# A fused graph layer and mixture-of-experts layer: epsilon and a scale inside ScalarE's root, merged one-hot and place operations, row notes on GpSimd, all weight squares on ScalarE

## The chip, the core and the metric

The kernel runs on one NeuronCore of a Trainium2 chip. Its engines work from queues of their own and meet at semaphores: TensorE (PE, matrix products into PSUM), VectorE (DVE), ScalarE (ACT), GpSimd (POOL) and SyncE (SP, which here only issues transfers). The metric is the device time of one execution in microseconds; lower is better.

## The reference

The input `x` is 64 x 128 tokens of 256 values. A graph layer comes first, then a router that sends each token to two of eight experts.

```
def _layernorm(x, axis=-1, eps=1e-05):
    m = jnp.mean(x, axis=axis, keepdims=True)
    v = jnp.var(x, axis=axis, keepdims=True)
    return (x - m) / jnp.sqrt(v + eps)
...
        logits = xt @ Wg + bg
        top_vals, top_idx = jax.lax.top_k(logits, TOP_K)
        top_probs = jax.nn.softmax(top_vals, axis=-1)
...
            h = jax.nn.silu(xt @ w1) * (xt @ w3)
            return (y + g[:, None] * (h @ w2), None)
...
    x = x + _L0_gnn_ref(_layernorm(x, axis=-1), adj, L0_gnn_weight, L0_gnn_bias)
    x = x + _L0_ffn_ref(_layernorm(x, axis=-1), L0_ffn_Wg, L0_ffn_bg, L0_ffn_W1, L0_ffn_W3, L0_ffn_W2)
```

The graph layer multiplies the tokens of each of the 64 samples by a 128 x 128 normalised adjacency matrix and a 256 x 256 weight and adds a bias.

## The kernel before

The 8192 tokens go through a first phase in 16 groups (n = 0 to 15) of 512, each of four tiles of 128 (G = 4). For a group TensorE forms `z` (adjacency times normalised rows, L1223), ScalarE copies it (`take_z`, L631), TensorE multiplies by the graph weight (`gnn`, L1240), VectorE adds the input (`residual`, L845, `h`) and takes the statistics for the second normalisation. A step later ScalarE writes the upper half of the normalised rows in 16 bits (`high_parts`, L660), GpSimd the lower half (`low_parts`, L488), TensorE turns the rows (L1253) and forms the router's logits (L1271). VectorE's `route` (L867) picks two experts, TensorE counts the tokens before each one (`picks_before`, L1279 to L1285), VectorE's `places` (L906) gives each token its slot, and GpSimd's `scatter` (L491) writes eight blocks of rows, with notes on each token, into a buffer in memory by indirect transfers (L499). `scatter(n)` comes two steps after group n up to step 7, and one step after it in the steps of kind tiles.

Every engine walks the same list of steps, and the order within a step is written out by hand for each engine; nothing is reordered. The kinds are:

- squares (n = 0 to 3) and scales (n = 4): the expert weights arrive, and the squares of those of two experts, six pieces of 128 x 1024, are made in each step for the weights of the step before. ScalarE makes four of the pieces (L673), VectorE two (L1126). TensorE adds them up (`sum_squares`, L1294). In step 4 the sum becomes a power of two (L1148, L1150, ScalarE's root at L728) by which the weights are scaled.
- cut (n = 5 to 7, and part of step 4): each weight is split into two 16-bit halves: the upper by ScalarE (L686), the lower by VectorE (L971) and for one piece of six by GpSimd (L510, L515).
- between steps 7 and 8 VectorE makes the first table of tiles (L1012 to L1031) and routes group 6.
- tiles (n = 8 to 14): two tiles of 256 routed rows go through the experts in each step; last and end (n = 15, 16) finish the groups.

Behind it come the rest of the 71 tiles: up and gate products (L1356), the gated activation, the down product (L1328), and an indirect transfer that adds the rows to the output (L534).

The second table of tiles (L993 to L1006) stands on VectorE behind tile 15; tile 17 can be loaded only when it is there.

The parts that the change touches are these. `stats_of` (L813) gathers mean and variance in four operations (L816) and adds epsilon in one more (L818); ScalarE's `root` (L582, instruction at L585) waits for it. `inverse` (L829) takes the reciprocal (L832), multiplies it for the second normalisation by 2^11 (L834) and makes the shift (L835). In `route` there are two one-hot operations (L883), `picks` (L891), three small operations that write the notes (margin L893, first expert L894, token number L895), and the addition that moves the token numbers to the next group (L900). In `places` two operations (L913) multiply the one-hots by the places. The order around them on VectorE in a step of kind squares, scales or cut:

```
statistics1(n + 1, 1 - par)
if not is_first(n, 2):
    route(n - 2, par)
inverse(n + 1, 0, std1_ready, norm1_ready, 1.0)
...
residual(n, par, range(0, 2))
if not is_first(n, 2):
    places(n - 2, par)
```

## Time and profile before

| | us |
|---|---|
| median of 3 runs | 863.07 (862.66 to 867.12) |
| the profiled execution | 864.95 |
| its span, first to last instruction | 863.2 |
| TensorE busy | 750.2 |
| VectorE busy | 561.3 |
| ScalarE busy | 420.1 |
| GpSimd busy | 421.1 |

A row of the profile in order of time has its start, its duration, engine, line, operation, what it writes and reads, how many like it follow one another, and in brackets the idle time of the engine in front of it with the instruction or transfer that ended it. A group of several has one duration from the first start to the last end. Waits that the profile can't ascribe are called issue. Steps are told by their start, that is by the first `z` product of their group: 73.0 us for step 4, then 92.1, 116.2, 138.7, and 160.6 for step 8.

### The profile page before, as it was taken

The page shows a single profiled execution, that of the slowest core. Times are in us where ns is not written, and L with a number is a line of the kernel's source. Part 1 is how long each engine was busy: PE and PEld are TensorE (multiplying, and loading weights), DVE is VectorE, ACT ScalarE, POOL GpSimd, SP SyncE. Part 2 cuts the span into 40 slices and gives each one's busy share as a digit, 9 for nine tenths or more (in the row PEclk, how much of TensorE's full clock was granted, in tenths as well). Part 3 has the DMA queues.
Part 4 walks back from the last instruction along what each step waited for, and adds up shares of the span by engine and source line. Part 5 has one row for each costly group of instructions (what it writes and reads, how often), then busy time and mean ns, then how long its engine had stood idle before and what let it go on. Part 6 is the DMA issues. An engine that isn't in the chain of part 4 may idle for free. (4 is left out here: it accounts for less than half of the span.)

```text
span 863.2 us, 23445 instructions
## 1 busy us (share of the span) xinstructions
PE 750.2 (87%) x6460; PEld 636.5 (74%) x6461; DVE 561.3 (65%) x2041; ACT 420.1 (49%) x1010; POOL 421.1 (49%) x365
## 2 busy tenths in 40 slices
PE   4688456689999999859699999999999999999992
PEld 3455344467777878748588888888888888888881
DVE  5667798876778777745565655665565556655651
ACT  3657676446566676632334434443444344434431
POOL 2247677537655666666334334433443344334433
PEclk9889676689999999969799999999999999999997
DMA  6983333346355564526454445445544444455433
GB/s 235 331 289 116 99 100 99 99 117 159 91 115 118 128 146 106 93 71 196 66 72 68 55 74 74 67 57 73 74 64 59 74 74 61 62 74 74 61 50 37
DMA packets 149662, 88.08 MB, mean 102 GB/s; under 512 B 100209, under 2 KB 141298, under 8 KB 149618
## 3 DMA queue, kind: packets, MB, share of 16 engines
q1 hardware_dynamic: 122866, 51.08, 25.0%
q0 software_dynamic: 26752, 36.46, 23.3%
q8 instruction: 22, 0.36, 0.2%
q14 instruction: 22, 0.18, 0.1%
HBM read 21.89 MB, written 47.00 MB: 80 GB/s over the span
## 5 line engine op out<-in xcount | busy, mean ns | idle before, releaser
L1356 PE MATMUL bank<-xt,weights 128*128 128x256 f16 x3408 | 391.5, 275 | 8.7 <-DMA xt<-routed 8.2
L1356 PEld LDWEIGHTS bank<-xt,weights 128*128 x3408 | 335.4, 99 | 51.7 <-issue 9.3
L534 POOL DMA_INDIRECT out_dram<-y,target x142 | 222.6, 1568 | 302.8 <-DVE y L1100 260.3
L610 ACT ACTIVATE silu<-bank,silu_scale 128x256 f32<-128x256 f32 x284 | 134.1, 472 | 220.3 <-PE bank L1356 203.2
L1328 PE MATMUL bank<-weights,shared 128*128 x1704 | 197.8, 273 | 0.8 <-DVE shared L1063 0.3
L1328 PEld LDWEIGHTS bank<-weights,shared 128*128 128x128 f16 x1704 | 165.8, 98 | 22.6 <-issue 3.1
L600 ACT CAST shared<-shared 128x256 f16<-128x256 f32 x284 | 113.5, 400 | 93.8 <-DVE shared L1077 93.8
L499 POOL DMA_INDIRECT routed<-rows,slot_index x128 | 130.6, 1020 | 58.2 <-issue 58.2
L1077 DVE SCALAR_TENSOR_TENSOR shared<-bank,up_scale,silu 128x256 f32<-128x256 f32 x284 | 131.7, 481 | 37.4 <-ACT silu L610 34.6
L1063 DVE TENSOR_TENSOR shared<-shared 128x256 f16<-128x256 f32 x284 | 121.6, 428 | 15.5 <-ACT shared L600 1.9
L1057 DVE CAST target<-staged 128x2 uint32<-128x2 int32 x71 | 12.1, 170 | 146.0 <-DMA out_dram<-y,target 146.0
L1240 PE MATMUL bank<-gw_sb,zt 128*128 128x256 f32 x256 | 85.3, 463 | 0.0
L488 POOL TENSOR_TENSOR rows<-xn,rows 128x256 f16<-128x256 f32 x64 | 51.0, 952 | 69.8 <-ACT rows L660 69.6
L1100 DVE TENSOR_SCALAR y<-bank,gate 128x256 f32<-128x256 f32 x142 | 62.1, 479 | 5.4 <-PE bank L1328 5.4
L1240 PEld LDWEIGHTS bank<-gw_sb,zt 128*128 128x128 f32 x256 | 50.5, 219 | 14.5 <-issue 3.3
L1223 PE MATMUL bank<-adj_t,xn 128*128 128x128 f32 x256 | 43.2, 309 | 3.5 <-ACT xn L592 3.5
L1238 PE MATMUL bank<-bias,ones 3*128 3x256 bf16 x64 | 19.3, 302 | 30.9 <-ACT zt L631 25.3
L845 DVE TENSOR_TENSOR h<-bank,xg 128x256 f32<-128x256 f32 x64 | 26.5, 420 | 29.6 <-PE bank L1240 29.6
L1223 PEld LDWEIGHTS bank<-adj_t,xn 128*128 128x128 f32 x256 | 41.1, 221 | 6.2 <-issue 3.6
L1238 PEld LDWEIGHTS bank<-bias,ones 3*128 3x128 bf16 x64 | 5.9, 92 | 45.0 <-ACT zt L631 25.7
L631 ACT COPY zt<-bank 128x256 f32<-128x256 f32 x64 | 22.7, 367 | 31.4 <-PE bank L1223 31.1
L649 ACT ACTIVATE xn<-h,shift,inv_std 128x256 f32<-128x256 f32 x64 | 35.0, 591 | 5.0 <-DVE shift L835 5.0
(143 smaller groups left out, 564.3 us busy)
## 6 DMA issues: line engine op xcount, KB each, us to landing
weights<-in_L_ffn_W_dram SPq DMA_DIRECT2D x24, 512.0 KB, 7.8
xg<-in_x_dram SPq DMA_DIRECT2D x16, 512.0 KB, 5.2
out_dram<-h SPq DMA_DIRECT2D x16, 512.0 KB, 3.5
out_dram<-y,target POOLq DMA_INDIRECT x142
routed<-pad_rows SPq DMA_DIRECT2D x8, 264.0 KB
routed<-rows,slot_index POOLq DMA_INDIRECT x128
xt<-routed SPq DMA_TRANSPOSE x71, 3.8
xr<-routed SPq DMA_DIRECT2D x71, 8.0 KB
```

Source lines behind the costliest of these rows:

```text
L488: nc.gpsimd.tensor_tensor(rows16[:, par, t, D:2 * D], xn2[:, par, t, :], rows16[:, par, t, 0:D], ALU.subtract).then_inc(low_ready, 1)
L499: pool.indirect_dma_start(routed, bass.IndirectOffsetOnAxis(ap=slot_index[:, par, k, t:t + 1], axis=0), rows[:, par, t, :], None).then_inc ...
L534: pool.indirect_dma_start(out, bass.IndirectOffsetOnAxis(ap=target[:, par, c:c + 1], axis=0), y[:, par, c, :], None, compute_op=ALU.add).t ...
L600: nc.scalar.copy(hh[:, par, 0, hc, :], hid[:, hc, :]).then_inc(hid_high, 1)
L610: nc.scalar.activation(silu[:, hc % 2, :], bank[hc][:, 0:TILE], ACT.Silu, scale=silu_scale[:, 0:1]).then_inc(silu_ready, 1)
L1063: nc.vector.tensor_tensor(hh[:, par, 1, hc, :], hid[:, hc, :], hh[:, par, 0, hc, :], ALU.subtract).then_inc(hid_low, 1)
L1077: nc.vector.scalar_tensor_tensor(hid[:, hc, :], bank[hc][:, TILE:2 * TILE], up_scale[:, 0:1], silu[:, hc % 2, :], ALU.mult, ALU.mult).then ...
L1100: scaled = nc.vector.tensor_scalar(y[:, par, c, :], y_bank(i, par, c), gate[:, par, c:c + 1], None, ALU.mult)
L1223: mm = nc.tensor.matmul(bank[t % 2][:, c * P:(c + 1) * P], xn[:, par, t, c * P:(c + 1) * P], adj_t[:, :], start=True, stop=True)
L1240: mm = nc.tensor.matmul(o, zt[:, t % 2, c * P:(c + 1) * P], gw_sb[:, c, :], start=False, stop=(c == KC - 1))
L1328: mm = nc.tensor.matmul(y_bank(i, par, c), hh[:, par, a, hc, c * P:(c + 1) * P], halves[:, bass.ds(w + ((4 + b) * PIECE + hc * D), D)], st ...
L1356: mm = nc.tensor.matmul(bank[hc][:, side * TILE:(side + 1) * TILE], halves[:, bass.ds(w + ((2 * side + a) * PIECE + k * HID + hc * P), P)] ...
```

## The change

Epsilon goes into ScalarE's root as a bias from a small tensor `eps`, and the scale 2^11 of the second normalisation becomes a factor 2^-22 on the variance under that root; VectorE's L818 and L834 go. The root now waits for the four gathering operations themselves. The two one-hot operations become one of twice the size, and so do the two in `places`. The three notes and the token addition go to GpSimd as a function `note`, called at the start of every `scatter`; VectorE's next `route` waits until they are written (`noted`). Two of six weight squares that VectorE made are made by ScalarE, three pieces of each expert in a row.

```diff
-    DVE_LINKS = {"cut": 36, "tiles": 36}
+    VAR_SCALE = (1.0, X_SCALE ** -2)
+
+    DVE_LINKS = {"cut": 23, "tiles": 23}
...
+        eps = sb("eps", [P, 2], F32)
...
+            for which, scale in enumerate(VAR_SCALE):
+                nc.gpsimd.memset(eps[:, which:which + 1], EPS * scale)
...
+            def note(n, par):
+
+                pool.wait_ge(picks_ready, n + 1)
+                if not is_first(n, 2):
+
+                    pool.wait_ge(scattered[par], (n - par) * (8 * TOP * G))
+                if not is_first(n):
+                    pool.wait_ge(token_ready, n)
+                pool.sem_inc(pool_passed)
+                nc.gpsimd.tensor_tensor(rows[:, par, :, MARGIN], top8[:, :, 0], top8[:, :, 1], ALU.subtract)
+                nc.gpsimd.tensor_copy(rows[:, par, :, TOKEN].bitcast(I32), token[:, :])
+                nc.gpsimd.tensor_copy(rows[:, par, :, FIRST], top_index[:, :, 0]).then_inc(noted, 1)
+
+                pool.wait_ge(noted, n + 1)
+                pool.sem_inc(pool_passed)
+                nc.gpsimd.tensor_scalar(token[:, :], token[:, :], G * P, None, ALU.add).then_inc(token_ready, 1)
+
             def scatter(n, par):
 
-
+                note(n, par)
                 pool.wait_ge(low_ready, (n + 1) * G)
                 pool.wait_ge(places_ready, n + 1)
...
             def root(n, which, ready, done):
 
-                act.wait_ge(ready, n + 1)
-                nc.scalar.activation(std[:, which, :], mean_var[:, which, :, 1], ACT.Sqrt).then_inc(done, 1)
+                act.wait_ge(ready, (n + 1) * G)
+                nc.scalar.activation(std[:, which, :], mean_var[:, which, :, 1], ACT.Sqrt,
+                                     bias=eps[:, which:which + 1], scale=VAR_SCALE[which]).then_inc(done, 1)
...
                 take_z(n, 3)
-                square("scales", (0, 1), (1, 0), (1, 1))
+                square("scales", (0, 1), (0, 2), (1, 0), (1, 1), (1, 2))
                 square("squares", (0, 0))
...
-                square("squares", (0, 1))
+                square("squares", (0, 1), (0, 2))
...
                 normalise2(n, par)
-                square("squares", (1, 0), (1, 1))
+                square("squares", (1, 0), (1, 1), (1, 2))
...
             def stats_of(which, ready):
 
                 for t in range(G):
-                    mark(nc.vector.bn_aggr(mean_var[:, which, t, :], stats[:, which, t, :]))
-                steps.wait()
-                nc.vector.tensor_scalar(mean_var[:, which, :, 1], mean_var[:, which, :, 1], EPS, None, ALU.add
-                                        ).then_inc(ready, 1)
+                    nc.vector.bn_aggr(mean_var[:, which, t, :], stats[:, which, t, :]).then_inc(ready, 1)
...
-            def inverse(n, which, std_ready, ready, scale):
+            def inverse(n, which, std_ready, ready):
 
                 dve.wait_ge(std_ready, n + 1)
                 link(nc.vector.reciprocal(inv_std[:, which, :], std[:, which, :]))
-                if scale != 1.0:
-                    link(nc.vector.tensor_scalar(inv_std[:, which, :], inv_std[:, which, :], scale, None, ALU.mult))
...
                 dve.wait_ge(logits_taken, n + 1)
+                if not is_first(n):
+
+                    dve.wait_ge(noted, n)
...
-                for k in range(TOP):
-                    mark(nc.vector.tensor_tensor(onehot[:, k, :, :],
-                                                 expert_no[:, :].unsqueeze(1).to_broadcast([P, G, E]),
-                                                 top_index[:, :, k].unsqueeze(2).to_broadcast([P, G, E]),
-                                                 ALU.is_equal))
-                steps.wait()
-                if not is_first(n, 2):
-
-                    dve.wait_ge(scattered[par], (n - par) * (8 * TOP * G))
+                link(nc.vector.tensor_tensor(
+                    onehot[:, :, :, :], expert_no[:, :].unsqueeze(1).unsqueeze(1).to_broadcast([P, TOP, G, E]),
+                    top_index[:, :, 0:TOP].rearrange("p t k -> p k t").unsqueeze(3).to_broadcast([P, TOP, G, E]),
+                    ALU.is_equal))
...
-                nc.vector.tensor_tensor(rows[:, par, :, MARGIN], top8[:, :, 0], top8[:, :, 1], ALU.subtract)
-                nc.vector.tensor_copy(rows[:, par, :, FIRST], top_index[:, :, 0])
-                mark(nc.vector.tensor_copy(rows[:, par, :, TOKEN].bitcast(I32), token[:, :]))
...
-                mark(nc.vector.tensor_scalar(token[:, :], token[:, :], G * P, None, ALU.add))
...
-                for k in range(TOP):
-                    mark(nc.vector.tensor_tensor(place_of[:, k, :, :], onehot[:, k, :, :], place[:, :, :], ALU.mult))
-                steps.wait()
+                link(nc.vector.tensor_tensor(place_of[:, :, :, :], onehot[:, :, :, :],
+                                             place[:, :, :].unsqueeze(1).to_broadcast([P, TOP, G, E]), ALU.mult))
...
-                    nc.vector.tensor_tensor(squares[:, k, SLOT - PIECE:SLOT], piece, piece, ALU.mult
-                                            ).then_inc(squares_dve, 1)
...
-                    pe.wait_ge(squares_act, (n * PAIR + k + 1) * 2)
-                    pe.wait_ge(squares_dve, n * PAIR + k + 1)
+                    pe.wait_ge(squares_act, (n * PAIR + k + 1) * 3)
```

On VectorE, the start of step 5 before (statistics of group 6, then the route of group 3):

```order
L816 BN_AGGR mean_var<-stats 128x2 x4
L818 TENSOR_SCALAR mean_var<-mean_var 128x4
L870 SCALAR_TENSOR_TENSOR logits<-bank,logit_scale,bg_sb 128x32
L876 MAX top<-logits 128x8 x4
L880 MAX_INDEX top_index<-top,logits 128x8 x4
L883 TENSOR_TENSOR onehot<-expert_no,top_index 128x32 x2
L891 TENSOR_TENSOR picks<-onehot 128x32
L893 TENSOR_TENSOR rows<-top 128x4
L894 CAST rows<-top_index 128x4
L895 COPY rows<-token 128x4
L898 TENSOR_REDUCE picks_sum<-picks 128x8
L900 TENSOR_SCALAR token<-token 128x4
```

The same place now:

```order
L840 BN_AGGR mean_var<-stats 128x2 x4
L889 SCALAR_TENSOR_TENSOR logits<-bank,logit_scale,bg_sb 128x32
L898 MAX top<-logits 128x8 x4
L902 MAX_INDEX top_index<-top,logits 128x8 x4
L904 TENSOR_TENSOR onehot<-expert_no,top_index 128x64
L908 TENSOR_TENSOR picks<-onehot 128x32
L912 TENSOR_REDUCE picks_sum<-picks 128x8
```

The addition of epsilon, one of the one-hot operations, the notes and the token addition are gone from VectorE's row.

On ScalarE in step 4, from the first square to the root of the weights' norm, before:

```order
L673 ACTIVATE shared<-weights 128x1024
L660 CAST rows<-xn 128x256 x2
L631 COPY zt<-bank 128x256
L673 ACTIVATE shared<-weights 128x1024 x3
L592 ACTIVATE xn<-xg,shift,inv_std 128x256 x4
L639 COPY rows_t<-bank 128x1024
L585 ACTIVATE std<-mean_var 128x4
L728 ACTIVATE norm<-norm 128x1
```

And now:

```order
L696 ACTIVATE shared<-weights 128x1024
L683 CAST rows<-xn 128x256 x2
L654 COPY zt<-bank 128x256
L696 ACTIVATE shared<-weights 128x1024 x5
L615 ACTIVATE xn<-xg,shift,inv_std 128x256 x4
L662 COPY rows_t<-bank 128x1024
L607 ACTIVATE std<-mean_var,eps 128x4
L752 ACTIVATE norm<-norm 128x1
```

Two more squares stand in front of the normalisation, the copy of the turned rows and the root.

On GpSimd from the last cut of step 7 through step 8 (the low parts of group 7, the scatters of groups 6 and 7, the first adds to the output), before:

```order
L515 TENSOR_TENSOR weights<-weights 128x1024
L488 TENSOR_TENSOR rows<-xn,rows 128x256 x4
L499 DMA routed<-rows,slot_index 67840x264 x16
L534 DMA out_dram<-y,target 8448x256 x2
L488 TENSOR_TENSOR rows<-xn,rows 128x256 x4
```

And now, from the low parts to the adds:

```order
L493 TENSOR_TENSOR rows<-xn,rows 128x256 x4
L505 TENSOR_TENSOR rows<-top 128x4
L506 COPY rows<-token 128x4
L507 CAST rows<-top_index 128x4
L511 TENSOR_SCALAR token<-token 128x4
L521 DMA routed<-rows,slot_index 67840x264 x8
L505 TENSOR_TENSOR rows<-top 128x4
L506 COPY rows<-token 128x4
L507 CAST rows<-top_index 128x4
L511 TENSOR_SCALAR token<-token 128x4
L521 DMA routed<-rows,slot_index 67840x264 x8
L556 DMA out_dram<-y,target 8448x256 x2
```

Four small operations stand in front of each group's eight transfers.

## Rows read from the trace of the kernel before

**Rows 1.** Windows: stretch, length, busy of PE, PEld, DVE, ACT, POOL; clock, DMA, GB/s.

```profile
92.10:116.20 24.10, 13.56 (x86) 10.20 (x84) 20.12 (x67) 17.64 (x29) 14.47 (x14) 0.65 0.21 68
116.20:138.70 22.50, 12.25 (x86) 8.98 (x83) 20.03 (x61) 13.96 (x26) 16.74 (x16) 0.76 0.31 100
138.70:160.60 21.90, 15.25 (x90) 11.26 (x87) 18.88 (x61) 14.10 (x26) 16.45 (x15) 0.63 0.32 104
...
416.90:863.00 446.10, 429.62 (x3912) 383.52 (x3912) 257.10 (x812) 176.70 (x486) 175.02 (x112) 0.98 0.46 65
```

**Rows 2.** Waits of PE, 89 to 180 us: waiting line, waited for, total, times, longest.

```profile
PE bank L1238 <- ACT zt L631: 18.1, 4, 8.0
PE bank L1279 <- DVE picks L891: 7.7, 3, 4.3
PE bank L1238 <- DVE h L845: 5.4, 4, 1.8
```

**Rows 3.** Timeline of DVE in step 6: start, duration, instruction.

```profile
122.89 2.20 DVE L818 TENSOR_SCALAR mean_var<-mean_var 128x4 f32<-128x4 f32 x1
...
126.59 1.45 DVE L883 TENSOR_TENSOR onehot<-expert_no,top_index 128x32 f32<-128x32 f32 x2
128.07 0.59 DVE L891 TENSOR_TENSOR picks<-onehot 128x32 bf16<-128x32 f32 x1
...
128.73 0.64 DVE L895 COPY rows<-token 128x4 int32<-128x4 int32 x1
...
130.28 0.76 DVE L845 TENSOR_TENSOR h<-bank,xg 128x256 f32<-128x256 f32 x2
```

**Rows 4.** Timeline of DVE in step 3, the same operations.

```profile
57.92 0.17 DVE L818 TENSOR_SCALAR mean_var<-mean_var 128x4 f32<-128x4 f32 x1
...
59.59 0.29 DVE L883 TENSOR_TENSOR onehot<-expert_no,top_index 128x32 f32<-128x32 f32 x2
```

**Rows 5.** Timeline of POOL in step 6; in brackets idle time before.

```profile
123.15 1.91 POOL L510 TENSOR_TENSOR weights<-weights,w_scale 128x1024 f32<-128x1024 f32 x1
125.23 2.13 POOL L515 TENSOR_TENSOR weights<-weights 128x1024 f16<-128x1024 f32 x1 [0.18 <-POOL weights L510]
127.32 2.66 POOL L488 TENSOR_TENSOR rows<-xn,rows 128x256 f16<-128x256 f32 x4
133.05 1.25 POOL L499 DMA_INDIRECT routed<-rows,slot_index  x1 [3.08 <-issue]
```

**Rows 6.** Groups of DVE by line, whole span: busy us, mean ns, idle before.

```profile
L818 DVE TENSOR_SCALAR mean_var<-mean_var 128x4 f32<-128x4 f32 x32 | 10.5, 327 | 1.1
```

**Rows 7.** Page, costliest groups: ACT with two pointer operands, and without.

```profile
L649 ACT ACTIVATE xn<-h,shift,inv_std 128x256 f32<-128x256 f32 x64 | 35.0, 591 | 5.0 <-DVE shift L835 5.0
...
L600 ACT CAST shared<-shared 128x256 f16<-128x256 f32 x284 | 113.5, 400 | 93.8 <-DVE shared L1077 93.8
```

**Rows 8.** Timelines of ACT and of DVE in step 4.

```profile
83.47 2.95 ACT L673 ACTIVATE shared<-weights 128x1024 bf16<-128x1024 f32 x3
...
89.80 0.31 DVE L834 TENSOR_SCALAR inv_std<-inv_std 128x4 f32<-128x4 f32 x1
```

**Rows 9.** Groups of POOL by line: its iota on four elements.

```profile
L472 POOL IOTA token<- 128x4 int32 x1 | 0.1, 126 | 0.0
```

**Rows 10.** Timelines of POOL and of PE in steps 8 and 9.

```profile
187.36 1.00 POOL L499 DMA_INDIRECT routed<-rows,slot_index  x1 [0.16 <-issue]
...
197.61 0.97 POOL L499 DMA_INDIRECT routed<-rows,slot_index  x1 [0.31 <-issue]
...
214.54 0.62 PE L1253 MATMUL bank<-ident,rows 128*128 128x128 f16 x8 [0.95 <-POOL rows L488]
```

**Rows 11.** Timelines of POOL, DVE and PE at the phase's end.

```profile
390.85 0.97 POOL L499 DMA_INDIRECT routed<-rows,slot_index  x1 [0.30 <-issue]
...
407.93 0.17 DVE L1057 CAST target<-staged 128x2 uint32<-128x2 int32 x1 [7.61 <-DMA out_dram<-y,target]
...
416.88 7.54 PE L1356 MATMUL bank<-xt,weights 128*128 128x256 f16 x48 [8.21 <-DMA xt<-routed]
```

31 lines of the change are left out of this document (10 added, 21 removed).

## The prediction

> **What bounds the kernel now.** I read the windows by stage first: each window of [rows 1] is one step of the first phase (one group of 512 tokens), and the last is everything behind it. From 416.9 us on TensorE is busy 429.6 of 446.1 us, and nothing in the change touches that part (54 of the 71 tiles). So the change can move the end only by moving the moment at which that part begins. Ahead of it the steps differ. In steps 5 and 6 (92.1 to 138.7) TensorE is busy 13.6 of 24.1 and 12.3 of 22.5 us, while VectorE is busy 20.1 and 20.0: VectorE sets the pace there. The waits of TensorE between 89 and 180 us [rows 2] say the same at second hand: 7.7 us for `picks`, 5.4 for `h`, and 18.1 for `zt`, which ScalarE copies late because its root waits for VectorE's statistics.
>
> Then I read VectorE in order of time in step 6 [rows 3]. The addition of epsilon, L818, takes 2.20 us there for four elements per partition, the two one-hot operations 1.45, `picks` 0.59, the copy of the token numbers 0.64. In step 3, where GpSimd computes nothing at that moment, the same L818 takes 0.17 and the one-hot pair 0.29 [rows 4]. GpSimd's rows beside them [rows 5] explain it: L818 ends at 125.09, when GpSimd's L510 (123.15 to 125.06) ends; the one-hot pair spans the end of L515 (127.36); `picks` ends at 128.66 with the second of the four L488. So a VectorE instruction of these kinds stands until the GpSimd instruction that is running has ended. Of all 32 L818 together 10.5 us are busy [rows 6]; at 0.17 they would be 5.4, so 5.1 us were standing, 2.0 of them in step 6.
>
> **The change part by part.** *Steps 5 to 7, VectorE.* With L818 gone, the logits start where L818 started, about 2.1 us earlier (its 2.20 less the overlap with its successor), and the merged one-hot comes at 124.5 in place of 126.59, inside L510, which ends at 125.06: about 0.5 us standing, less if GpSimd has moved up. `picks` then comes just behind the start of L515, and I take it to stand until that ends, 127.4, or some 1.5 to 2 us. The three notes and the token addition no longer stand in VectorE's row (L895 0.64 here, against 0.17 free). From `picks` to `h` (L845) is 1.0 us by the rows, less the two standing copies. That puts L845 at about 127.8 in place of 130.28: 2.5 us. If `picks` slips in ahead of L515 it is about 4.2; if every wait falls back to the same GpSimd ends as now it is 0.6. I take 2.5, since two of six exposed operations remain. TensorE's third and fourth `gnn` product of the step wait for `h`, and the turned rows and the second root wait for those, so the step gets shorter by it. For steps 5 and 7 together I take 2.65 of the remaining 3.1 us of L818's standing, since in step 5 TensorE's own products come close behind. In step 8 the route in front of `h` is 0.25 shorter. Sum: -5.4 us.
>
> Does GpSimd allow it? In step 6 it stood 3.08 us before its scatter [rows 5], for `places`, of which some 0.8 are there whenever it waits; 2.3 us of room, less a note. The gain per step can go to 1.5 or so before GpSimd's row is full, and the first of these steps starts with more; I keep 2.5 for one step and 1.3 for the others.
>
> *The second scale and epsilon inside the root.* L834 (0.2 us) goes from every second inverse, L818 from both. In steps 5 to 7 the tail behind the second root is set by ScalarE's cuts, so L834 is worth nothing there. The root gets a pointer operand: ScalarE's scale-and-shift with two pointers takes 591 ns, its copy of the same size 400 [rows 7], so one costs 0.1 us; on the path in four steps: +0.4.
>
> *All squares by ScalarE.* A square is 0.95 to 0.98 us on ScalarE (2.95 for three, [rows 8]). In steps 2 and 3 ScalarE has 1.9 us more ahead of `zt`, but TensorE's sum of squares then ends about where it ends now, since VectorE's `rows_t` comes sooner. In step 4 two more squares stand before the next normalisation, the rows' copy and the second root: +1.9. VectorE's squares go (it had time there), and of its inverse L834, 0.31 here with a small gap behind it [rows 8]: net +1.5.
>
> *Notes by GpSimd.* Four operations on four elements, the last behind a semaphore. GpSimd's nearest rows are an iota of 128x4 at 126 ns [rows 9] and L515's turn-around behind L510, 0.18 us [rows 5]; three at 0.13 to 0.17, the turn-around and one more make 0.65 to 0.85. I take 0.75. The upper bound is four times L488, 2.66 us for 256 columns each [rows 5], and 0.18: 2.8 us; four elements lie much nearer the iota. Most notes are hidden in the wait for `places`. Not hidden are those of step 8, where the scatters of groups 6 and 7 follow one another and the low parts with gaps of 0.16 and 0.31 only [rows 10], and the low parts behind them are what TensorE waits for at 214.54 (0.95 us): 2 x 0.75 = +1.5. At the end of the phase the last scatter follows the one before it without a gap (390.85), and then everything hangs on GpSimd: its adds land at 407.93, VectorE makes the tile table, and TensorE gets its tile at 416.88 after 8.21 us of waiting [rows 11]. The note in between costs 0.75, the one before it 0.4; what the route and `places` lose in operations in step 14 and again behind it (each time the notes' issue, the token addition and one of two merged operations, some 0.45 to 0.65 us by [rows 3, 4]) gives it back: 0.
>
> The rows of before have no small operation with inputs on GpSimd. Here the Trainium skill speaks against the change: its page *GPSIMD Engine Reference*, § 4.1 Engine selection, says that elementwise work on two inputs belongs on VectorE and is about two times slower on GpSimd. By that rule a note would be an estimated 1.3 us (four operations, twice the 0.16 to 0.17 that VectorE takes for such) and the time 862.3 us, which lies within the forecast's own range.
>
> *Steps 9 to 14.* TensorE is nearly full; VectorE starts its tile some 0.4 us sooner (L834, and L818 twice, at the free 0.17 and its gap) in the two steps in which TensorE still waits for GpSimd: -0.8.
>
> *Sum.* +1.5 - 5.4 + 0.4 + 1.5 + 0 - 0.8 = -2.8 us. The profiled execution took 864.95 us, which would become 862.15; the median of the runs is 863.07, which gives 860.3 us.
>
> **The rivals.** *A, more than that (25%).* `picks` gets ahead of L515 and the two following steps do as well as step 6: -9 instead of -5.4 is the most, -6.4 in all, 856.7 us. For it: L510 and L515 are 0.17 us apart, just where the one-hot would end.
>
> *B, the wait moves (25%).* GpSimd's stretch of six operations ends at 129.98 whatever VectorE does before; the one-hot stands to L515's end, `picks` to the next L488's. Then a step gains 0.6, three gain 1.8 in place of 5.15, and the sum is +0.5: 863.6 us. That the change doesn't speed up VectorE's part at all (the merged operations have the same elements as two, 0.29 us for the pair) is the same case.
>
> *C, slower: the notes (8%).* About 3.6 notes lie on the path (two in step 8, 1.6 at the end). At 0.75 each they cost what the sum holds; at 1.55 the change is worth nothing (0.75 + 2.8/3.6); at the upper bound of 2.8 they cost 7.4 us more, GpSimd's room in steps 5 to 7 is gone too, and the time is 863.07 + 4.6 + 3 = about 871. For it: all of GpSimd's time behind 380 us is on the path. Against it: its short operations in the rows are all under 0.2 us.
>
> **How the numbers follow.** The forecast (-2.8) has 42%, A 25%, B 25%, C 8%. A measurement of this kernel can tell about 0.5%, 4.3 us, from no change, so faster means under 858.8 and slower over 867.4. From the forecast a third lies below (its own range is 857.5 to 862.5), from A nearly nine tenths, from B and C nothing: faster 0.36, same 0.57, slower 0.07. The range from 855.0 to 865.5 leaves out C and the far end of A.
>
> **What would show it.** Right: in the new profile no VectorE instruction of steps 5 to 7 in the place of L818 stands for 2 us; the steps that took 22.5 and 21.9 us take 19.5 to 21; step 4 is about 1.5 us longer, with five squares in a row on ScalarE; a note is 0.6 to 0.9 us from the end of the low parts to the first scatter in step 8; TensorE gets tile 17 two to four us before 416.9. Wrong: the one-hot and `picks` standing at the same GpSimd ends as before (B); a note of over 1.5 us (C); or ScalarE's squares making steps 2 and 3 longer as well, which would add up to 1.9 us each.

## The result, and the profile after

| | before | changed |
|---|---|---|
| median of the runs, taken together | 865.29 us (862.66 to 867.12, 6 runs) | 859.52 us (858.3 to 862.27, 6 runs) |
| the profiled execution | 864.95 | 862.27 |
| its span | 863.2 | 860.5 |
| VectorE, ScalarE, GpSimd busy | 561.3, 420.1, 421.1 | 534.2, 430.8, 429.1 |

The ratio is 0.993, with a 95% interval of 0.9909 to 0.995: 5.8 us less, twice the 2.8 of the forecast. The time itself, 859.5 us, lies near the forecast's 860.3 and inside its range, but partly because six runs put the kernel before at 865.3 us, where the forecast had started from the 863.1 of three. The profiled execution of the changed kernel happened to be the slowest of its six. A second profile of the same kernel (experiment 5) has a span of 857.6.

The lengths of the steps, each the difference of two starts of the first `z` product, in us:

| | start of 1 | 1 to 3 | 4 | 5 | 6 and 7 | 8 | 9 | 10 to 14 | from 15 on | span |
|---|---|---|---|---|---|---|---|---|---|---|
| before | 20.0 | 53.0 | 19.0 | 24.1 | 44.4 | 37.3 | 28.6 | 131.5 | 505.2 | 863.2 |
| changed | 20.5 | 51.5 | 22.5 | 21.7 | 41.2 | 37.9 | 31.2 | 128.0 | 505.9 | 860.5 |
| changed, second profile | 20.5 | 50.1 | 23.1 | 21.7 | 39.8 | 37.4 | 31.1 | 128.1 | 505.8 | 857.6 |

So the change wins in steps 1 to 3, 5 to 7 and 10 to 14, and loses in steps 4 and 9. The forecast had the second of these gains near its size, the first at nothing, the third at 0.8, and both losses too small. The windows of the changed kernel, steps 4, 6 and 9, then the part that is not touched (columns as in [rows 1]):

```profile
72.04:94.56 22.52, 15.75 (x110) 9.62 (x108) 10.29 (x52) 17.05 (x30) 14.14 (x20) 0.92 0.44 145
...
116.30:136.87 20.57, 13.75 (x88) 10.20 (x84) 17.31 (x52) 14.07 (x26) 17.46 (x19) 0.67 0.33 103
...
195.38:226.59 31.21, 27.49 (x227) 22.57 (x226) 18.34 (x76) 17.41 (x40) 20.91 (x27) 0.89 0.49 113
...
414.33:860.50 446.17, 429.70 (x3912) 383.63 (x3912) 257.10 (x812) 176.95 (x486) 174.51 (x112) 0.98 0.46 65
```

The last row has TensorE busy 429.7 of 446.17 us, as in [rows 1]: behind tile 17 nothing moved, as forecast.

**Step 6, VectorE.** The timeline that answers to [rows 3]:

```profile
123.07 0.22 DVE L889 SCALAR_TENSOR_TENSOR logits<-bank,logit_scale,bg_sb 128x32 f32<-128x32 f32 x1
...
124.66 0.77 DVE L904 TENSOR_TENSOR onehot<-expert_no,top_index 128x64 f32<-128x64 f32 x1
125.46 0.19 DVE L908 TENSOR_TENSOR picks<-onehot 128x32 bf16<-128x32 f32 x1
125.69 0.21 DVE L912 TENSOR_REDUCE picks_sum<-picks 128x8 f32<-128x32 bf16 x1
125.93 1.73 DVE L916 TENSOR_TENSOR running<-running,picks_sum 128x8 bf16<-128x8 bf16 x1
...
128.21 0.74 DVE L864 TENSOR_TENSOR h<-bank,xg 128x256 f32<-128x256 f32 x2
```

GpSimd beside it, which answers to [rows 5]:

```profile
123.44 1.90 POOL L532 TENSOR_TENSOR weights<-weights,w_scale 128x1024 f32<-128x1024 f32 x1
125.51 2.13 POOL L537 TENSOR_TENSOR weights<-weights 128x1024 f16<-128x1024 f32 x1 [0.18 <-POOL weights L532]
127.60 2.56 POOL L493 TENSOR_TENSOR rows<-xn,rows 128x256 f16<-128x256 f32 x4
130.13 0.20 POOL L505 TENSOR_TENSOR rows<-top 128x4 f32<-128x4 f32 x1
130.27 1.18 POOL L506 COPY rows<-token 128x4 int32<-128x4 int32 x1
...
132.57 1.05 POOL L521 DMA_INDIRECT routed<-rows,slot_index  x1 [0.57 <-issue]
```

The logits stand in the place of the addition of epsilon and take 0.22. The one-hot stands 0.5 us, to the end of L532 (125.34). `picks` slips in ahead of L537, as rival A had it; but the addition to `running` a little later then stands for 1.73 us until L537 ends (127.64). `picks_sum` between them, a reduction, takes its 0.21 us while L537 is running. `h` comes at 128.21 in place of 130.28, in a step that starts 0.1 us later: 2.2 us sooner. The step got 2.0 us shorter (20.57 for 22.54). In the second profile it got 3.5 us shorter (19.0) with the same rows on VectorE; the difference is TensorE's clock (experiment 5).

**Step 4, TensorE and ScalarE.** The sum of squares (L1287) and what it waits for:

```profile
73.23 1.24 PE L1287 MATMUL bank<-shared,ones 128*128 128x512 bf16 x5
77.41 2.48 PE L1287 MATMUL bank<-shared,ones 128*128 128x512 bf16 x6 [2.93 <-ACT shared L696]
...
89.21 1.47 PE L1287 MATMUL bank<-shared,ones 128*128 128x512 bf16 x6 [1.57 <-ACT shared L696]
```

```profile
74.42 2.93 ACT L696 ACTIVATE shared<-weights 128x1024 bf16<-128x1024 f32 x3
...
81.49 0.71 ACT L683 CAST rows<-xn 128x256 f16<-128x256 f32 x2 [3.42 <-DMA routed<-rows,slot_index]
...
84.31 4.85 ACT L696 ACTIVATE shared<-weights 128x1024 bf16<-128x1024 f32 x5
...
92.07 0.30 ACT L607 ACTIVATE std<-mean_var,eps 128x4 f32<-128x4 f32 x1
```

Before, TensorE waited for squares in this step once, for 0.21 us. Five squares in a row were forecast (2.95 us of three in [rows 8] became 4.85), the wait of 2.93 at the step's start was not: ScalarE's last three squares of step 3 end at 77.35, and TensorE stands at their sum with all its `gnn` products behind it. Not all of that wait lengthens the step. ScalarE's high parts and the third copy of `z` behind them come at 81.49, 9.45 us into the step, when an earlier scatter has landed, and without this wait they come 9.0 us into it (experiment 1). (In the second profile the waits for squares in this step are three, 3.4 us in all.)

**Steps 8 and 9, GpSimd and TensorE.** The rows that answer to [rows 10], with the note in full:

```profile
184.04 0.70 POOL L493 TENSOR_TENSOR rows<-xn,rows 128x256 f16<-128x256 f32 x1 [0.61 <-ACT rows L683]
184.71 0.20 POOL L505 TENSOR_TENSOR rows<-top 128x4 f32<-128x4 f32 x1
184.85 0.19 POOL L506 COPY rows<-token 128x4 int32<-128x4 int32 x1
184.98 0.18 POOL L507 CAST rows<-top_index 128x4 f32<-128x4 uint32 x1
185.37 0.24 POOL L511 TENSOR_SCALAR token<-token 128x4 int32<-128x4 int32 x1 [0.20 <-POOL rows L507]
186.16 1.05 POOL L521 DMA_INDIRECT routed<-rows,slot_index  x1 [0.55 <-issue]
```

```profile
213.01 0.61 PE L1247 MATMUL bank<-ident,rows 128*128 128x128 f16 x8 [2.63 <-POOL rows L493]
214.17 1.00 PE L1247 MATMUL bank<-ident,rows 128*128 128x128 f16 x8 [0.55 <-POOL rows L493]
...
215.96 0.48 PE L1265 MATMUL bank<-wg,rows_t 128*128 128x8 f16 x12 [0.48 <-DVE rows_t L883]
216.30 5.09 PE L1349 MATMUL bank<-xt,weights 128*128 128x256 f16 x24
```

From the low parts' end (184.74) to the first scatter are 1.42 us, where there were 0.16: a note costs 1.2 us or a little more, 0.87 for its four operations and 0.4 in which the first indirect transfer behind it starts later than otherwise. Two of them push the low parts of group 8 back. TensorE waits 3.2 us for them in place of 0.95, and 0.48 for `rows_t` in place of 1.51, so 3.7 us in all in place of 2.5, and its next 24 products take 5.09 us. In the kernel before they took 4.03, and in kernels 3, 4, 6 and 12 below 2.78. The windows over that stretch, of the changed kernel and then of the kernel before, have the granted clock in the third number from the end (0.50 and 0.64):

```profile
216.00:220.00 4.00, 4.00 (x30) 2.94 (x31) 3.51 (x24) 0.90 (x2) 2.18 (x2) 0.50 0.12 10
```

```profile
217.00:221.00 4.00, 4.00 (x35) 3.13 (x36) 3.57 (x29) 0.90 (x2) 2.18 (x2) 0.64 0.13 13
```

0.50 is the lower of the clock's two levels, 1.2 GHz, for the whole stretch: the gap is paid a second time behind it, with 2.3 us here against the full rate and 1.1 against the kernel before.

**The phase's end.** The rows that answer to [rows 11]:

```profile
389.27 1.05 POOL L521 DMA_INDIRECT routed<-rows,slot_index  x1 [0.57 <-issue]
```

```profile
405.33 0.17 DVE L1069 CAST target<-staged 128x2 uint32<-128x2 int32 x1 [9.47 <-DMA out_dram<-y,target]
```

```profile
414.33 7.69 PE L1349 MATMUL bank<-xt,weights 128*128 128x256 f16 x48 [10.37 <-DMA xt<-routed]
```

Tile 17 comes 2.55 us sooner, after 2.2 us more of waiting.

### The profile page after: what moved, and what is told of

Read it like the earlier page. It is cut to its first block and busy times, and to the rows that moved or that the text cites. A ratio compares the mean times of both kernels' runs of the same rounds, so it can differ in the third digit from the quotient of the medians.

```text
span 860.5 us, 23389 instructions
## 1 busy us (share of the span) xinstructions
PE 750.3 (87%) x6456; PEld 637.2 (74%) x6461; DVE 534.2 (62%) x1889; ACT 430.8 (50%) x1018; POOL 429.1 (50%) x431
## 3 DMA queue, kind: packets, MB, share of 16 engines
q1 hardware_dynamic: 122866, 51.08, 24.9%
q0 software_dynamic: 26752, 36.46, 23.3%
## 5 line engine op out<-in xcount | busy, mean ns | idle before, releaser
L633 ACT ACTIVATE silu<-bank,silu_scale 128x256 f32<-128x256 f32 x284 | 133.7, 471 | 216.4 <-PE bank L1349 197.4
L1089 DVE SCALAR_TENSOR_TENSOR shared<-bank,up_scale,silu 128x256 f32<-128x256 f32 x284 | 131.4, 481 | 29.4 <-ACT silu L633 26.4
L1075 DVE TENSOR_TENSOR shared<-shared 128x256 f16<-128x256 f32 x284 | 123.8, 436 | 15.8 <-ACT shared L623 1.9
L493 POOL TENSOR_TENSOR rows<-xn,rows 128x256 f16<-128x256 f32 x64 | 46.6, 909 | 64.1 <-ACT rows L683 51.6
L864 DVE TENSOR_TENSOR h<-bank,xg 128x256 f32<-128x256 f32 x64 | 26.4, 417 | 38.5 <-PE bank L1234 38.3
```

The costliest lines, as they stand in the source:

```text
L493: nc.gpsimd.tensor_tensor(rows16[:, par, t, D:2 * D], xn2[:, par, t, :], rows16[:, par, t, 0:D], ALU.subtract).then_inc(low_ready, 1)
L633: nc.scalar.activation(silu[:, hc % 2, :], bank[hc][:, 0:TILE], ACT.Silu, scale=silu_scale[:, 0:1]).then_inc(silu_ready, 1)
L1075: nc.vector.tensor_tensor(hh[:, par, 1, hc, :], hid[:, hc, :], hh[:, par, 0, hc, :], ALU.subtract).then_inc(hid_low, 1)
L1089: nc.vector.scalar_tensor_tensor(hid[:, hc, :], bank[hc][:, TILE:2 * TILE], up_scale[:, 0:1], silu[:, hc % 2, :], ALU.mult, ALU.mult).then ...
```

## The experiments

Three series, each with its own runs of the kernel before: medians 866.24 us (23 runs), 866.00 (29) and 866.07 (17). "Less" is against these. The ratios have 95% intervals. In what follows, the moved parts are the squares (ScalarE or VectorE) and the notes (GpSimd or VectorE). The kernels that are built on the kernel before (4, 7, 8 and 11) also have the small tensor `eps`, and `picks` doesn't wait in them for an earlier scatter to land, as it doesn't in the changed kernel; in the kernel before VectorE never stood more than 0.14 us in front of `picks`.

**1. Squares back on VectorE.** The rest stays as changed.

```diff
-                square("scales", (0, 1), (0, 2), (1, 0), (1, 1), (1, 2))
+                square("scales", (0, 1), (1, 0), (1, 1))
...
-                square("squares", (0, 1), (0, 2))
+                square("squares", (0, 1))
...
-                square("squares", (1, 0), (1, 1), (1, 2))
+                square("squares", (1, 0), (1, 1))
```

(and VectorE's `square(0)`, `square(1)` of the kernel before.)

> The changed kernel with two of the six squares back on VectorE. The changed kernel took 5.8 us less than the kernel before in the median. Theory (squares on the path): in step 4 of the changed kernel TensorE's sum waits 2.9 us for squares and the second root comes late, the step takes 22.5 us against 19.0; with the squares back step 4 takes 19 to 20 us, the kernel 1.5 to 3 us less than the changed one, that is 7.5 to 9 us less than the kernel before. Rival (GpSimd sets the pace from step 4 on and absorbs it): step 4 gets shorter, step 5 longer by as much, and the kernel stays at 5.8 less, within 0.5 us.

Measured: 860.17 us (11 runs), ratio 0.9927 (0.9903 to 0.9951), 6.1 us less than before. Step 4 took 20.1 us, but steps 1 to 3 took 53.8 in place of 51.5 and 50.1. As a whole the squares are worth nothing here; the rival has the number, though not the reason: what step 4 loses was won ahead of it, not given back behind it.

**2. Notes back on VectorE.**

```diff
             def scatter(n, par):
-                note(n, par)
...
+                nc.vector.tensor_tensor(rows[:, par, :, MARGIN], top8[:, :, 0], top8[:, :, 1], ALU.subtract)
+                nc.vector.tensor_copy(rows[:, par, :, FIRST], top_index[:, :, 0])
+                mark(nc.vector.tensor_copy(rows[:, par, :, TOKEN].bitcast(I32), token[:, :]))
...
+                mark(nc.vector.tensor_scalar(token[:, :], token[:, :], G * P, None, ALU.add))
```

> The changed kernel with the three notes and the token addition back on VectorE. Theory (a note costs GpSimd 1.3 to 1.45 us and GpSimd's row of 20.56 us per step sets the pace of steps 6 and 7): steps 6 and 7 take 19.3 to 20 us in place of 20.6, step 9 loses the 2.6 us it grew by, the end gains 1.3 or so: 3 to 5 us less than the changed kernel, 9 to 11 less than the kernel before. Rival (what freed VectorE in steps 5 to 7 was that the notes left it): the note copies stand behind GpSimd's instructions, h comes 1 to 2 us later in each of three steps, which eats the gain: 4 to 7 us less than the kernel before.

Measured: 859.63 us (12 runs), ratio 0.9925 (0.9898 to 0.9952), 6.6 less. The theory's 9 to 11 is refuted as a sum; the rival's 4 to 7 holds. By steps: step 9 took 28.5 us in place of 31.2, the end 504.8 in place of 505.9, but steps 5 to 7 took 63.3 in place of 62.9 and 61.5. Over all profiles with epsilon in the root, steps 5 to 7 take 63.3 to 65.1 us with the notes on VectorE (five profiles) and 61.5 to 63.2 with them on GpSimd (five): there the notes on GpSimd gain, some 1.8 us in the mean.

**3. Both back**, so that the root and the merged operations are left (edits 1 and 2 together).

> The changed kernel with squares and notes both back on VectorE, so that epsilon and scale in the root and the two merged operations are left. Theory (both moved parts cost, the root pays): 4.5 to 7 us less than the changed kernel, 10 to 13 less than the kernel before, about 853.5 us. Rival (the parts share one critical path and don't add): no more than the better of the two runs with one part back, within 0.5 us.

Measured: 853.87 us (6 runs), ratio 0.9871 (0.9833 to 0.9908), 12.4 less, as the theory had it. Repeated below. VectorE in step 6 of it:

```profile
121.62 0.82 DVE L882 TENSOR_TENSOR onehot<-expert_no,top_index 128x64 f32<-128x64 f32 x1
122.48 0.19 DVE L886 TENSOR_TENSOR picks<-onehot 128x32 bf16<-128x32 f32 x1
122.59 2.10 DVE L891 TENSOR_TENSOR rows<-top 128x4 f32<-128x4 f32 x1
```

Here the margin's note stands for 2.10 us in the place of `running`. On VectorE the notes do stand behind GpSimd, as the rival of experiment 2 says; in the changed kernel `running` stands there in its place, for 1.73.

**4. The root alone.** The kernel before with epsilon and scale inside the root.

```diff
-                act.wait_ge(ready, n + 1)
-                nc.scalar.activation(std[:, which, :], mean_var[:, which, :, 1], ACT.Sqrt).then_inc(done, 1)
+                act.wait_ge(ready, (n + 1) * G)
+                nc.scalar.activation(std[:, which, :], mean_var[:, which, :, 1], ACT.Sqrt,
+                                     bias=eps[:, which:which + 1], scale=VAR_SCALE[which]).then_inc(done, 1)
```

(without L818 and L834.)

> The kernel before with epsilon and the scale inside ScalarE's root, and nothing else. Theory (the 5.1 us in which the addition of epsilon stood behind GpSimd are the gain): within 1 us of the kernel that has the merged operations too, 9 to 12 us less than the kernel before. Rival (the merged one-hot and place operations, each an issue and a wait on a semaphore less, carry a good part, and alone the wait moves on to the two one-hot operations): 1 to 4 us less than the kernel before.

Measured: 858.2 us (7 runs), ratio 0.992 (0.9888 to 0.9953), 8.0 less. That lies between the two expectations. This one part brings as much as the whole change or more (859.4 us over 18 runs, with intervals that overlap). In its profile steps 5 to 7 took 63.7 us in place of 68.5, step 9 27.4 in place of 28.6, steps 10 to 14 128.5 in place of 131.5.

**5. The changed kernel again**, no edit.

> The changed kernel itself once more, so that the four kernels of this call can be held against it on one chip, and with a second profile. Both theories: 5 to 7 us less than the kernel before. If the profile of the first run was slow through the granted clock of steps 1 to 3 and 9 alone, then this profile has the same waits in steps 4 to 8 within 0.5 us, the same two notes of 1.45 us in step 8, and differs in how long the stretch of TensorE at half rate is.

Measured: 859.42 us (12 runs), ratio 0.9928 (0.9899 to 0.9957). Step 9 is 31.1 us again, with waits of 2.71 and 0.55 and 4.83 for the 24 products; step 4 23.1. Steps 6 and 7 differ by 1.4 us between the two profiles of this one kernel, not within 0.5. The difference is in step 6 (20.6 and 19.0), where VectorE's rows are the same from the logits to the third `h`, and it is TensorE's clock. The last `gnn` products and the turned rows of the step, first profile and then this one:

```profile
131.30 2.08 PE L1234 MATMUL bank<-gw_sb,zt 128*128 128x256 f32 x4
...
133.16 1.91 PE L1247 MATMUL bank<-ident,rows 128*128 128x128 f16 x16
```

```profile
129.49 1.13 PE L1234 MATMUL bank<-gw_sb,zt 128*128 128x256 f32 x4
...
130.46 1.06 PE L1247 MATMUL bank<-ident,rows 128*128 128x128 f16 x16
```

The granted clock over these stretches is 0.50 in the first (130 to 134 us) and 1.00 in the second (129.24 to 133.24): the lower level and the full 2.4 GHz. Step 3 differs by 1.4 us too, at a mean clock of 0.73 and 0.81. So a single profile gives the length of steps 1 to 3 and 5 to 7 to some 1.5 us only. From step 10 to 14 the clock is 0.99 to 1.00 in every profile.

**6. Squares of steps 1 to 3 on ScalarE, of step 4 shared**, notes on VectorE.

```diff
-                    if kind not in ("squares", "scales") or n == 0:
+                    if kind != "scales":
                         return
```

(VectorE's `square`, against kernel 3; ScalarE's lists for kind squares are those of the changed kernel.)

> As the kernel with squares and notes back on VectorE, but the squares of steps 1 to 3 all by ScalarE; only step 4 has two on VectorE. Theory (ScalarE's squares shorten steps 1 to 3 by 1.5 to 2 us, since VectorE is freed there, and cost 2 to 3.5 us in step 4 alone, where the norm and the second root wait for them): 1.5 to 2 us less than the kernel with both back, 14 less than the kernel before. Rival (squares on ScalarE cost in steps 1 to 3 as well, and the shorter steps in the profiles are a matter of clock and transfers): 0 to 2 us more than the kernel with both back.

Measured: 855.43 us (6 runs), ratio 0.9861 (0.9817 to 0.9906), 10.6 less, against 853.87 and 855.36 for kernel 3. Steps 1 to 3 took 50.7 us in place of 52.0 and 53.0, and step 4 19.5 in place of 18.8. The total does not tell it from kernel 3: that is the rival's 0 to 2 us more, and the 1.5 to 2 us less are not shown.

**7 and 8. Squares alone, notes alone**, each on the kernel before.

```diff
-                square("scales", (0, 1), (1, 0), (1, 1))
+                square("scales", (0, 1), (0, 2), (1, 0), (1, 1), (1, 2))
...
-                square("squares", (0, 1))
+                square("squares", (0, 1), (0, 2))
...
-                square("squares", (1, 0), (1, 1))
+                square("squares", (1, 0), (1, 1), (1, 2))
```

```diff
             def scatter(n, par):
 
+                note(n, par)
```

(in 8 without VectorE's notes and token addition.)

> The kernel before with all six squares on ScalarE, and nothing else. Theory: steps 1 to 3 shorter by 1.5 to 2, step 4 longer by 2 to 3.5: 0 to 2 us more than the kernel before. Rival by the pair of notes_back and both_back, which differ in the squares alone and lie 5.8 us apart: 5 to 6 us more than the kernel before.

> The kernel before with the notes and the token addition on GpSimd, and nothing else. Theory (a note costs GpSimd 1.3 us; step 9 waits for two of them, and its gap makes the clock fall for longer; 1 to 2 lie on the end of the phase; VectorE gains three copies in each route): 2.5 to 5 us more than the kernel before. Rival of the prediction's sum (0.75 us each, 2.1 us on the path, 1.3 won back on VectorE): 0 to 1 us more than the kernel before.

Measured: squares alone 866.98 us (12 runs), ratio 1.0003 (0.9972 to 1.0033); notes alone 865.85 (12 runs), ratio 0.9987 (0.9954 to 1.0019). Both are no change. With the squares step 4 took 20.8 and steps 1 to 3 50.8 (53.0 before). With the notes step 9 took 31.0 us, as in every kernel with notes on GpSimd, and steps 5 to 7 64.3 in place of 68.5. The theory had the loss right and the gain of VectorE's freed row too small. How much of the 4.2 us is the notes' a single profile can't tell: in the profile of the squares alone, whose edit doesn't touch these steps, they took 67.0, with step 6 at 18.9 us (22.5 before), where L818 didn't stand.

**9. Squares of step 4 shared**, everything else as changed (the edit of 6 with the notes on GpSimd).

> The changed kernel with VectorE making two squares in step 4 alone; the squares of steps 1 to 3 and the notes stay as changed. Theory (the squares of step 4 on ScalarE cost 2 to 4 us, in front of the norm and of the second root, while those of steps 1 to 3 pay): step 4 takes 19.5 us in place of 22.5 to 23.1, of which step 5 gives back 1 at most; 2 to 4 us less than the changed kernel, about 856.5 us. Rival (with the notes on GpSimd the later steps are set by GpSimd, and what step 4 wins is lost again by step 9): within 1 us of the changed kernel.

Measured: 858.99 us (6 runs), ratio 0.9909 (0.9878 to 0.9941), 7.1 less, 0.4 less than the changed kernel: the rival's number. Step 4 took 21.2 us, not 19.5: the wait at its start belongs to the squares of step 3, which this kernel leaves on ScalarE.

**10. The note of group 6 ahead of the low parts** in step 8.

```diff
                 if kind == "tiles":
+                    if is_first(n, LEAD + 2):
+                        note(n - 2, par)
                     low_parts(n - 1, 1 - par)
                     if is_first(n, LEAD + 2):
-                        scatter(n - 2, par)
+                        scatter(n - 2, par, True)
```

> The changed kernel with the note of group 6 issued in front of the low parts of group 7 in step 8, where GpSimd stands idle for 12 us, in place of behind them. Theory (the two notes of step 8 lie on the path to the low parts of group 8, for which TensorE waits 2.6 to 2.7 us in step 9): that wait falls by 1.2 to 1.45 us, the stretch at half rate behind it gets shorter, and the kernel takes 1.3 to 2.5 us less than the changed one. Rival (TensorE would wait there for something else, the rows' copy or the landing of the add, as in the kernel with the notes back): step 9 gets shorter by under 0.5 us.

Measured: 860.1 us (6 runs), ratio 0.9925 (0.9896 to 0.9954). TensorE in step 9 of it:

```profile
213.64 0.61 PE L1250 MATMUL bank<-ident,rows 128*128 128x128 f16 x8 [1.73 <-POOL rows L493]
214.79 0.62 PE L1250 MATMUL bank<-ident,rows 128*128 128x128 f16 x8 [0.54 <-POOL rows L493]
216.20 0.48 PE L1268 MATMUL bank<-wg,rows_t 128*128 128x8 f16 x12 [0.39 <-DVE rows_t L886]
216.54 4.03 PE L1352 MATMUL bank<-xt,weights 128*128 128x256 f16 x24
```

The wait fell by 0.9 to 1.0 us and the products behind it by 0.8 to 1.1; the step took 28.9 us in place of 31.1 and 31.2. That shows that the notes of step 8 make step 9 longer, and that the clock's part goes with the gap. The total, 859.4 us for the changed kernel and 860.1 for this one, shows none of the 1.3 to 2.5 us that the theory had; where its runs lose what step 9 wins is not shown.

**11. The merged operations alone.**

```diff
-                for k in range(TOP):
-                    mark(nc.vector.tensor_tensor(place_of[:, k, :, :], onehot[:, k, :, :], place[:, :, :], ALU.mult))
-                steps.wait()
+                link(nc.vector.tensor_tensor(place_of[:, :, :, :], onehot[:, :, :, :],
+                                             place[:, :, :].unsqueeze(1).to_broadcast([P, TOP, G, E]), ALU.mult))
```

(and the same for the one-hot.)

> The kernel before with one-hot and place operations merged, and nothing else. The kernel with root and merging took 4.3 us less than the one with the root alone. Theory (a merged operation saves an issue and makes picks earlier in each step): 1 to 4 us less than the kernel before. Rival (merging pays only where epsilon no longer stands ahead of it, since otherwise picks waits for the same GpSimd instruction): within 1 us of the kernel before.

Measured: 864.37 us (12 runs), ratio 0.9982 (0.9961 to 1.0004), 1.7 less. It lies inside the theory's span, but the interval takes in no change.

**12. Kernel 3 again**, no edit.

> The kernel with the root and the merged operations alone, once more, to put more runs behind the fastest version and to have a second profile of step 9. Theory: 10 to 13 us less than the kernel before. In its first profile TensorE had no stretch at half rate in step 9 (25.9 us); if that was chance, this profile has 27 to 28.5 us there and a time nearer to 856.

Measured: 855.36 us (6 runs), ratio 0.9879 (0.9851 to 0.9907), 10.7 less. Over both series its twelve runs have a median of 855.1 us, the eighteen of the changed kernel 859.4. It is faster than both kernels. TensorE in its step 9:

```profile
210.83 0.62 PE L1250 MATMUL bank<-ident,rows 128*128 128x128 f16 x8 [0.41 <-POOL rows L492]
...
212.75 0.46 PE L1268 MATMUL bank<-wg,rows_t 128*128 128x8 f16 x12 [0.78 <-DVE rows_t L864]
213.07 2.78 PE L1353 MATMUL bank<-xt,weights 128*128 128x256 f16 x24
```

So 25.9 us there was no chance: 26.4 now, with 1.2 us of waiting and no half-rate stretch.

The profiles by steps, in us (columns as in the table above):

| kernel | 1 to 3 | 4 | 5 | 6 and 7 | 8 | 9 | 10 to 14 | from 15 on |
|---|---|---|---|---|---|---|---|---|
| before | 53.0 | 19.0 | 24.1 | 44.4 | 37.3 | 28.6 | 131.5 | 505.2 |
| 7 squares alone | 50.8 | 20.8 | 24.9 | 42.1 | 37.0 | 28.4 | 133.7 | 505.7 |
| 8 notes alone | 53.9 | 20.1 | 23.3 | 41.0 | 37.6 | 31.0 | 132.9 | 505.8 |
| 11 merged alone | 54.5 | 19.0 | 23.3 | 41.7 | 37.4 | 28.3 | 132.8 | 504.4 |
| 4 root alone | 53.7 | 18.8 | 22.9 | 40.8 | 37.1 | 27.4 | 128.5 | 505.0 |
| 3 root, merged | 52.0 | 18.8 | 22.8 | 41.7 | 37.1 | 25.9 | 127.9 | 503.8 |
| 12 the same | 53.0 | 18.8 | 24.0 | 41.1 | 37.1 | 26.4 | 128.2 | 505.0 |
| 6 and early squares | 50.7 | 19.5 | 22.8 | 40.7 | 36.4 | 26.7 | 127.4 | 505.9 |
| 2 and squares | 49.9 | 20.9 | 22.8 | 40.5 | 37.7 | 28.5 | 129.4 | 504.8 |
| 1 and notes | 53.8 | 20.1 | 21.8 | 40.1 | 37.2 | 31.0 | 128.3 | 506.7 |
| 9 and early squares, notes | 52.5 | 21.2 | 22.0 | 39.8 | 37.4 | 31.1 | 127.9 | 505.6 |
| 10 changed, a note ahead | 52.5 | 22.5 | 22.2 | 41.0 | 37.7 | 28.9 | 128.4 | 505.7 |
| changed | 51.5 | 22.5 | 21.7 | 41.2 | 37.9 | 31.2 | 128.0 | 505.9 |
| 5 the same | 50.1 | 23.1 | 21.7 | 39.8 | 37.4 | 31.1 | 128.1 | 505.8 |

Two columns separate without overlap. Steps 10 to 14 take 131.5 to 133.7 us in the four profiles with epsilon on VectorE and 127.4 to 129.4 in the ten with it in the root. Step 9 takes 31.0 to 31.2 with both notes of step 8 behind the low parts, 28.9 with one, 25.9 to 28.6 with none. In another the tendency is plain: steps 1 to 3 take 49.9 to 52.5 us with their squares on ScalarE (seven profiles, 51.1 in the mean), 52.0 to 54.5 otherwise (seven, 53.4).

## Why the prediction was right, and where its steps were not

The direction is right, and for steps 5 to 7 the reason. That the total came out within the range is in part luck: the errors of its terms cancelled, two gains that it had at nothing or almost nothing against costs that it had too small, and the kernel before turned out 2.2 us slower than the median the forecast started from.

- **Steps 5 to 7: right in the mechanism, and in the size as far as can be told.** The sum had -5.15 for them. The profiles give 68.5 before and 62.9 and 61.5 changed, 5.6 to 7.0 less, and 4.8 less with the root alone. But these steps move by some 1.5 us with the clock alone, and the squares alone took 67.0 in them: against that it is 4.1 to 5.5. No instruction stands 2 us in the place of L818. That one of the later operations stands instead, for 1.5 to 2 us, was the step "I take it to stand until that ends"; it is `running` rather than `picks`. Steps 6 and 7 took 20.6 and 20.6 us, and 19.0 and 20.8 in the second profile, where the forecast had 19.5 to 21.
- **"Steps 9 to 14 ... -0.8": the mechanism was missed.** Steps 10 to 14 are 3.5 us shorter, 3.0 of it with the root alone. I had counted L818 and L834 at their free 0.17 and a gap. But the same standing exists there. VectorE in step 10 of the kernel before, and then of the kernel with the root alone:

```profile
236.49 0.17 DVE L818 TENSOR_SCALAR mean_var<-mean_var 128x4 f32<-128x4 f32 x1
...
236.94 0.67 DVE L1044 COPY staged<-xr 128x2 int32<-128x2 int32 x1
237.51 0.76 DVE L1045 TENSOR_SCALAR own<-xr,tile_expert 128x2 f32<-128x2 f32 x1
238.30 0.59 DVE L1048 SCALAR_TENSOR_TENSOR margin<-own,xr 128x2 f32<-128x2 f32 x1
```

```profile
231.24 0.17 DVE L1044 COPY staged<-xr 128x2 int32<-128x2 int32 x1
231.38 0.23 DVE L1045 TENSOR_SCALAR own<-xr,tile_expert 128x2 f32<-128x2 f32 x1
231.64 0.16 DVE L1048 SCALAR_TENSOR_TENSOR margin<-own,xr 128x2 f32<-128x2 f32 x1
```

  GpSimd's transfer issue and low parts begin at 236.56 and 237.58 in the first and at 231.88 and 232.91 in the second. Counted from the steps' starts (226.53 and 221.51), VectorE reaches L1044 0.7 us sooner, gets all three in ahead of them, and begins the tile's products (L1077) 1.9 us sooner. In the same step TensorE's wait of 0.51 for the low parts is gone, and the one for `rows_t` went from 1.05 to 0.66. A 0.7 became a 1.9 as the order of two engines changed, and step 10 got 1.5 us shorter (27.2 to 25.7).
- **"TensorE's sum of squares then ends about where it ends now" in steps 2 and 3: wrong both ways.** Steps 1 to 3 got 1.5 to 2.9 us shorter. TensorE's waits for VectorE's `rows_t` there fell from 7.0 us to 3.1 and 2.7 in the two profiles, those for `zt` from 5.7 to 3.9, and new ones for ScalarE's squares take 3.0 and 3.3 back. The 1.9 per step that would have shown the forecast wrong didn't come.
- **Step 4, "+1.5": too small.** It measured +3.5 and +4.1. The five squares in a row are there, and by themselves they cost what the sum had: 1.3 and 1.9 us (9 against the two profiles of the changed kernel), 1.4 with the notes on VectorE (6 against 2). What the term lacked is two other things. The first is the wait for squares that were made a step earlier, 2.93 us at the step's start. Experiment 9, with two squares of step 4 back and those of step 3 not, still has it (21.2 us for the step); with all back and the notes on GpSimd it is 20.1 us (experiments 1 and 8). So the wait is worth 1.1 of the step, and 0.7 with the notes on VectorE (6 against 3 and 12). The second is the note, 1.1 to 1.3 us more (20.1 against 19.0 before and 18.8 with neither): ScalarE's high parts wait for the landing of a scatter that starts a note later, and TensorE waits 1.5 to 1.6 us for `zt` there in experiments 1 and 8, 0.4 in the kernel before. The prediction had every note of this step hidden.
- **The note, "I take 0.75": it costs 1.2 or slightly more.** The four operations take 0.87 us; the sum had no term for the later start of the first transfer behind them (0.55 to 0.57 of idle in step 8, where 0.16 to 0.31 stood). The two notes of step 8 and the lower clock behind the gap made step 9 longer by 2.5 us against the kernel before and by 4.7 to 5.3 against kernels 3 and 12, where the sum had 1.5. In the rest from step 15 on the six profiles with notes on GpSimd lie between 505.6 and 506.7 us, the eight others between 503.8 and 505.9: some 0.9 us on average, where the sum had 0.

  The Trainium skill (*GPSIMD Engine Reference*, § 4.1 Engine selection), by which elementwise work on two inputs is about two times slower on GpSimd and on one input about as fast, stood behind the prediction's estimated 1.3 us per note. That is near what was measured, but by luck: the prediction doubled all four operations, and only the margin's subtraction reads two tensors. The rows don't show the ratio: 0.20 us for the subtraction against 0.15 on VectorE, 0.18 to 0.24 for the other three against 0.16 to 0.17. What makes up the rest are GpSimd's turn-around behind a semaphore (0.20) and the late transfer.
- **The root's pointer operand, 0.1 us: right.** 0.21 became 0.30.
- **Rival A and B: both half right.** `picks` did get ahead of GpSimd's second operation, and the wait did move on. The sum of A (-6.4) is the nearest to what was measured, by other terms. The squares and the notes as such, "C, slower", didn't make the kernel slower than before; but in company of the root and the merged operations each costs 4 to 5 us (experiments 1 and 2 against 3 and 12).

What stays open: alone, squares and notes change nothing (7, 8); beside the root and the merging each takes about 5 us; both together take 4.3, not 10. The table accounts for the notes: beside the root and the merging they add 4.6 to 5.1 us in step 9 (2.4 in the kernel before), 1.3 in step 4 and some 0.9 from step 15 on, and take some 1.8 off steps 5 to 7. For the squares there is one profile, kernel 2. Against kernels 3 and 12 it is shorter in steps 1 to 3 and longer in steps 4 (2.1), 9 (2.1 to 2.6, with 24 products at 4.18 us for 2.78) and 10 to 14 (1.2 to 1.5). So step 9 loses its full-rate stretch in kernel 2 as it does with the notes, and it can lose it only once. That fits the sum of 4.3, and also that shared squares in step 4 are worth 0.4 us with the notes on GpSimd (9 against the changed kernel) and 4.2 without (6 against 2, where step 9 is 26.7 for 28.5). But no experiment shows that the squares shorten or lengthen step 9, and the profile of kernel 2 was one of its fastest runs; where its other runs lose 2 us is not seen.

## What to carry to other kernels

A short operation that stands behind another engine's long one costs the other's rest, so look in every step, not only where it is 2 us long, for how close the two engines' rows pass each other: 0.7 us at the right place in step 10 gave 1.5, and steps 10 to 14 together gained 3.0 by the same edit, and the next operation takes the place of the one removed. Split a bundled change before keeping it: the root and the merging alone bring 11 us, the whole bundle 6. And work moved to an idle engine is paid where that engine is waited for: count the start of its next transfer, and the slower TensorE behind the gap. And before a step's length in a single profile is credited to an edit, look at the granted clock there, or profile the same kernel twice.

## What the runs showed of the hardware

- Many of VectorE's short operations stand until GpSimd's running one has ended: the addition of epsilon 2.20 us, `running` 1.73, a margin's note 2.10, a copy of two elements 0.67. Not all do: the reduction `picks_sum` took 0.21 us in the middle of L537, and the logits' maxima and their indices ran inside L532 (123.44 to 125.34) at their usual length. GpSimd's also stand for VectorE's: in step 6 the copy of the token numbers took 1.18 us (L506 above) and ended with VectorE's L983 (130.11 to 131.40), against 0.19 in step 8.
- On GpSimd an operation on four elements takes 0.18 to 0.25 us where nothing stands in its way, and three follow one another every 0.13 to 0.14; of the 48 subtractions and copies of the notes in the changed kernel 20 take 0.75 to 1.18. The indirect transfer behind a note starts 0.55 to 0.57 us after the last operation in steps 6 to 8, and up to 1.07 in others. It takes 1.05 itself, where the first of a row without a note takes 0.99 to 1.00 in step 8 and the later ones 0.96 to 0.98.
- A gap of some 3.7 us in TensorE's work (2.63, 0.55 and 0.48) was followed by 24 products in 5.09 us, one of 2.7 (1.73, 0.54, 0.39) by the same in 4.03, and one of 1.2 (0.41, 0.78) by 2.78. The gap alone does not decide it: the kernel with the root alone waited 0.55 and 1.66 and had 2.78, kernel 2 waited 0.55 and 1.63 and had 4.18, and kernel 11 waited 1.11 and 0.88 and had 4.30.
